# One ScalarE instruction for the exponentials of both heads of a chunk, in a fused attention and expert layer

## The edit

The exponentials of both heads of a chunk are one instruction over both banks of ST, which starts when both heads' scores are there. The counts of `probs_ready` go by one for a chunk, not two, and the wait for the banks of ST stands ahead of head 0 only.

```diff
@@ TensorE: score_chunk
-                wait(pe, S["probs_ready"], 2 * NC * s + 2 * i + a - 1)
+                if a == 0:
+                    wait(pe, S["probs_ready"], NC * s + i)
@@ TensorE: values_product
-                pe.wait_ge(S["probs_ready"], 2 * NC * s + 2 * i + 2)
+                pe.wait_ge(S["probs_ready"], NC * s + i + 1)
@@ ScalarE: exponentials
-                for a in range(2):
-                    act.wait_ge(S["scores"], 2 * NC * s + 2 * i + a + 1)
-                    fn(probs(s, i)[:, a, :], ST[:, a, 0:w], ACT.Exp).then_inc(S["probs_ready"], 1)
+                act.wait_ge(S["scores"], 2 * NC * s + 2 * i + 2)
+                fn(probs(s, i), ST[:, :, 0:w], ACT.Exp).then_inc(S["probs_ready"], 1)
@@ VectorE and GpSimd: add
-                dve.wait_ge(S["probs_ready"], 2 * NC * s + 2 * i + 2)
+                dve.wait_ge(S["probs_ready"], NC * s + i + 1)
-                pool.wait_ge(S["probs_ready"], 2 * NC * s + 2 * i + 2)
+                pool.wait_ge(S["probs_ready"], NC * s + i + 1)
```

## The program it belongs to

```python
q = _rmsnorm(q, q_rms_w)
k = _rmsnorm(k, k_rms_w)
gate = jax.nn.softplus(jnp.einsum('bthd,hd->bht', k, u_n) / math.sqrt(D))
bias = -dist[None, None] * omega_eff[None, :, None, None] * gate[:, :, None, :]
bias = jnp.where(causal[None, None], bias, -jnp.inf)
scores = jnp.einsum('bihd,bjhd->bhij', q, k) * scale + bias
attn = jax.nn.softmax(scores, axis=-1)
y = jnp.einsum('bhij,bjhd->bihd', attn, v).reshape(B, T, H * D)
return y @ Wproj
```

## The kernel as it stood

| | before |
|---|---|
| median of 3 runs | 857.14 us (848.4 to 857.24) |
| the profiled execution, its own time | 848.37 us |
| its span | 846.3 us |
| granted TensorE clock, mean | 0.929 |
| TensorE busy | 769.6 us, 91% |
| VectorE busy | 498.3 us, 59% |
| ScalarE busy | 454.8 us, 54% |
| GpSimd busy | 397.5 us, 47% |
| exponentials (L754), 384 instructions | 133.4 + 34.6 us |

### Profiler output for the unedited kernel

The page is one execution under the profiler, slowest core; times in us unless marked ns, Lnnn a source line. Parts: engine busy times, 40 slices in busy tenths (PEclk is TensorE's granted clock), DMA queues, the critical chain, the costliest instruction groups (busy, mean ns, idle before and its releaser), DMA issues.

```text
span 846.3 us, 11786 instructions
## 1 busy us (share of the span) xinstructions
PE 769.6 (91%) x3778; PEld 469.8 (56%) x3778; DVE 498.3 (59%) x1265; ACT 454.8 (54%) x909; POOL 397.5 (47%) x266
## 2 busy tenths in 40 slices
PE   2647899999999999999999999999999999999994
PEld 2433656565565656565655657565565657564542
DVE  6666566566666265765666363566667572666422
ACT  2323365665656356666656463665656563654450
POOL 1020257373645446473736346373636556374552
PEclk9957599999999699999999796999999996999995
DMA  5181532607080623516080803408080714316104
GB/s 147 30 195 22 115 77 46 141 18 173 8 176 14 141 51 76 116 43 142 17 171 12 171 20 77 108 16 175 8 177 15 163 27 109 77 37 145 21 4 106
DMA packets 42041, 71.60 MB, mean 85 GB/s; under 512 B 6747, under 2 KB 27995, under 8 KB 41980
## 3 DMA queue, kind: packets, MB, share of 16 engines
q1 hardware_dynamic: 35324, 66.00, 34.5%
q0 software_dynamic: 6144, 4.72, 3.3%
q10 hardware_dynamic: 512, 0.13, 0.1%
HBM read 14.17 MB, written 5.65 MB: 23 GB/s over the span
## 4 chain that ended last, share of the span: by engine, by line
PE 84%; DVE 8%; ACT 3%; DMA 2%; issue 2%; POOL 0%; ACTq 0%; DVEq 0%; SPq 0%; POOLq 0%
PE AV L464 18%; PE SM L431 12%; PE ST L446 8%; PE ST L447 8%; PE XB L401 7%; PE XB L362 5%; PE XB L363 4%; PE XB L364 4%; PE XB L409 4%; PE XB L473 4%; PE XB L508 3%; ACT KM L700 2%; PE ST L452 2%; PE XB L491 2%; DVE causal_scores L944 1%
## 5 line engine op out<-in xcount | busy, mean ns | idle before, releaser
L1242 POOL TENSOR_TENSOR prob_sums<-prob_sums,probs 128x1024 f32<-128x1024 f32 (+3 forms) x112 | 212.7, 1899 | 156.1 <-ACT probs L754 110.0
L754 ACT ACTIVATE probs<-ST 128x512 f32<-128x512 f32 (+3 forms) x320 | 133.4, 463 | 95.3 <-PE ST L452 59.5
L431 PE MATMUL SM<-KM,QM 96*128 96x512 f32 (+3 forms) x384 | 168.5, 444 | 13.9 <-DVE row_max L944 5.9
L944 DVE CUSTOM_DVE_ANT_0 causal_scores<-SM,causal_of_max 128x128 bf16<-128x128 f32 (+3 forms) x256 | 123.7, 489 | 68.6 <-PE SM L431 64.9
L431 PEld LDWEIGHTS SM<-KM,QM 96*128 96x128 f32 x384 | 72.6, 190 | 126.3 <-issue 44.2
L446 PE MATMUL ST<-cross 128*128 128x512 f32 (+3 forms) x384 | 141.0, 375 | 0.8 <-ACT prob_sums L754 0.6
L464 PE MATMUL AV<-probs,v 128*64 128x512 f32 (+3 forms) x640 | 136.3, 506 | 0.0
L447 PE MATMUL ST<-QM,KM 97*128 97x512 f32 (+3 forms) x384 | 133.9, 356 | 0.0
L947 DVE TENSOR_REDUCE row_max_halves<-SM 128x1 f32<-128x512 f32 x128 | 88.3, 690 | 47.7 <-PE SM L431 47.4
L446 PEld LDWEIGHTS ST<-cross 128*128 128x128 f32 x384 | 75.6, 197 | 33.8 <-issue 22.5
L1228 POOL DMA_INDIRECT residual_and_experts<-expert_rows,slot_token_pair x32 | 53.2, 1663 | 80.5 <-DMA residual_and_experts<-expert_rows,slot_token_pair 78.0
(11 more groups left out here) (138 smaller groups left out, 1255.7 us busy)
## 6 DMA issues: line engine op xcount, KB each, us to landing
cross<-qk_hi SPq DMA_DIRECT2D x64, 256.0 KB
cross<-qk_lo SPq DMA_DIRECT2D x64, 256.0 KB, 6.5
KM<-qk_hi SPq DMA_DIRECT2D x32, 256.0 KB, 4.0
QM<-qk_hi SPq DMA_DIRECT2D x32, 256.0 KB, 4.8
w_gate_up<-in_gup SPq DMA_DIRECT2D x16, 192.0 KB
w_raw<-in_w SPq DMA_DIRECT2D x16, 128.0 KB, 6.2
w_down<-in_dwn SPq DMA_DIRECT2D x16, 96.0 KB
token_table<-attn_out_T SPq DMA_DIRECT2D x1, 1280.0 KB, 5.7
```

Of the source, the lines that this page charges most:

```text
L431: mm(SM[:, g % 2, 0:w], QM[b][0:MROW, a, ib * P:(ib + 1) * P], KM[b][0:MROW, a, j0:j0 + w], start=True, stop=True).then_inc(S["max_scores" ...
L754: fn(probs(s, i)[:, a, :], ST[:, a, 0:w], ACT.Exp).then_inc(S["probs_ready"], 1)
L944: v.tensor_tensor_reduce(biased[:, g % 2, 0:w], SM[:, g % 2, 0:w], causal[:, CH - w:CH], 1.0, NEG, ALU.add, ALU.max, o).then_inc(S["max_ta ...
L1242: g_.tensor_tensor(sums, sums, probs(s, i), ALU.add).then_inc(S["sums_added"], 1)
```

## A guess before measuring

TensorE, busy 91% of the span, was taken to bound the loop. Late scores of 0.8 and 1.0 us, less about 0.1 us for a shorter last exponential, gave about +1.7 us: 858 us, range 849 to 863.

## On the chip

Slower: a run takes 1.6% more time than it did.

| | before | after |
|---|---|---|
| median of 4 runs | 856.9 us (848.4 to 857.24) | 869.09 us (864.21 to 874.46) |
| the profiled execution: span | 846.3 us | 872.4 us |
| granted TensorE clock, mean | 0.929 | 0.899 |
| TensorE busy | 769.6 us | 793.8 us |
| ScalarE busy | 454.8 us | 442.4 us |

The kernel became slower: the ratio is 1.016, with a 95% interval of 1.009 to 1.024. The profiled execution before (848.37 us) is the fastest of its four, the one after (874.46 us) the slowest of its four, so the two profiles lie further apart than the medians, which differ by 12.2 us. In a later comparison, on one chip, the kernel after took 866.25 us against 855.37, a ratio of 1.0125 (1.006 to 1.019).

What follows compares the result with a forecast made beforehand.

Steps and rivals of the forecast that it cites:

- the rest of the kernel stays put: Everything outside the late score places and the shorter last exponential: claimed unchanged, so nothing was added for it.
- the sum: Whole kernel: 0.8 us and 1.0 us of late scores, less about 0.1 us, so about +1.7 us.
- late scores in the last steps: Last pair: TensorE's next scores wait for the exponentials; two full-width places (0.8 us), about four narrower ones (1.0 us).
- the saving on ScalarE: Exponentials: 192 fewer instructions save little; two of 512 columns take 1.08 us together, one over 1024 takes 1.06.
- the middle steps have room: Middle pair: exponentials end near 306.97, not 306.54; scores are overwritten at 309.70, 2.7 us to spare, nothing lost.
- One place with scores of the full 512 columns: Last pair: next scores start at 812.1 in place of 811.72, 0.4 us late, with about 0.2 us to TensorE's restart.
- The other places: One more full-width place, 0.4 us late, and about four narrower ones waiting for the second head's share, 0.25 us each.
- The rival that did not come: All four off-diagonal chunks of all 16 pairs lose overlap: 64 x 0.4 = 26 us, 883 us; no own chance given.

## Review

### Why the prediction was wrong

The prediction was 858 us, in a range of 849 to 863, with 10% for slower by over 1%. The kernel took 869.09 us against 856.9.

**The main cause: TensorE's clock.** The loop of 16 steps has stretches in which TensorE's granted clock is 0.50 (1.2 GHz), mostly for 13.7 us, and the kernel after had more of them: 8 in its profiled execution against 4 before. Each cost about 6.0 us (a step took 51.4 us in place of 45.3 to 45.4), and the last one after, 17.1 us long, 7.6 us. These two executions are the slowest after and the fastest before; the difference of the medians, 12.2 us, is worth about two stretches (an estimate, 12.2 / 6.0). Each stretch began 2.7 to 3.3 us after the start of one block of work, the eight products for the gate of the keys, which work on two columns each. With this block cut into two groups of four, one of them earlier, and the same work, no such stretch was left in the loop: the kernel before took 827.47 us and the kernel after 826.11. All of the loss went with the stretches; the 1.4 us between these two is within the spread of their runs.

**The step that failed** is "the rest of the kernel stays put": the sum counted 1.7 us of late scores in the last steps and put everything else at nothing. It knew waits and durations only, and took TensorE's clock as given, where the profiles show 4 low stretches before and 8 after. The profile before had shown the clock's dips, and three earlier runs had lain between 848.4 and 857.24 us; the prediction used that spread as noise, and as a bound for the range. It is not noise around one value (with the gate's products cut in two, four runs of the kernel before lay within 1.1 us): it is the number of low stretches, and a change can move it. Nothing in the sum could say which way. (From 857.14 us, the median it had, the sum gives 858.8 us; the 858 us is a little less.)

**How the change moved it.** The low stretches come in series, in steps that follow one another. Within a series the falls of the clock are 51.20 us apart in either kernel, while a step with a stretch takes 51.37 us, so each one brings the fall closer to the block's start, by 0.14 to 0.22 us up to the end of the loop; the closest was 2.7 us. Between two series lie three ordinary steps, those without a stretch, and the falls on either side of them are 187.7 us apart in both kernels. An ordinary step is 0.09 us shorter after (45.32 against 45.41 us), so the distance won back between two series was 0.34 and 0.38 us after against 0.10 and 0.16 before. The kernel after came into a series at a distance of 3.22 us and stayed for four steps; the kernel before came in at 2.99 and stayed for two. That this is the reason for the higher count agrees with the traces, and the sensitivity is shown: three short mask products more in each step brought the kernel after from 866.25 to 853.05 us. The length of the ordinary step alone was not isolated, since these products lengthened only the slow steps, and the number in a single execution varies (8 and 6 in two profiles of the kernel after). That the block must be cut, and not only moved, was not tested apart.

**The 0.09 us.** The prediction held the saving on ScalarE for worthless in the middle steps. It was small but there. Laid side by side from the gate's products on, an ordinary step of the two kernels runs alike, within 0.03 us, up to one place: between the two halves of the query projection TensorE waits for a spare bank. The profile names VectorE as the one that frees it (L934), behind its copy of the values (L931). From the timeline of the kernel before:

```profile
366.26 1.06 ACT L754 ACTIVATE probs<-ST 128x512 f32<-128x512 f32 x2
367.47 2.38 POOL L1242 TENSOR_TENSOR prob_sums<-prob_sums,probs 128x1024 f32<-128x1024 f32 x1 [3.75 <-ACT probs L754]
...
375.24 2.36 POOL L1208 TENSOR_TENSOR qk_lo<-qk,qk_hi 128x1024 f32<-128x1024 f32 x1
376.12 1.52 DVE L877 SCALAR_TENSOR_TENSOR gate_work<-gate_work 128x16 f32<-128x16 f32 x1 [0.15 <-DVE v L931]
...
379.47 0.69 DVE L931 COPY v<-XB 128x512 f32<-128x512 f32 x1
379.85 0.40 PE L364 MATMUL XB<-xn_hi,w_hi 128*128 128x512 f32 x1
380.27 0.19 PEld L362 LDWEIGHTS XB<-xn_hi,w_lo 128*128 128x128 f32 x1 [0.45 <-DVEq L934]
380.27 0.51 PE L362 MATMUL XB<-xn_hi,w_lo 128*128 128x512 f32 x1
```

and from that of the kernel after:

```profile
281.60 1.00 ACT L754 ACTIVATE probs<-ST 128x1024 f32<-128x1024 f32 x1
282.74 2.38 POOL L1242 TENSOR_TENSOR prob_sums<-prob_sums,probs 128x1024 f32<-128x1024 f32 x1 [3.34 <-ACT probs L754]
...
290.51 2.38 POOL L1208 TENSOR_TENSOR qk_lo<-qk,qk_hi 128x1024 f32<-128x1024 f32 x1
291.45 1.47 DVE L877 SCALAR_TENSOR_TENSOR gate_work<-gate_work 128x16 f32<-128x16 f32 x1 [0.15 <-DVE v L931]
...
294.75 0.68 DVE L931 COPY v<-XB 128x512 f32<-128x512 f32 x1
295.20 0.39 PE L364 MATMUL XB<-xn_hi,w_hi 128*128 128x512 f32 x1
295.55 0.19 PEld L362 LDWEIGHTS XB<-xn_hi,w_lo 128*128 128x128 f32 x1 [0.39 <-DVEq L934]
295.55 0.50 PE L362 MATMUL XB<-xn_hi,w_lo 128*128 128x512 f32 x1
```

From the last product of the first half to the first of the second it is 0.35 us in place of 0.42. The saving comes in by a detour. The one exponential takes 1.00 us in place of 1.06, and GpSimd's addition waits for it. GpSimd then has work without a gap up to its product of `qk_lo` (L1208), and VectorE's small gate instruction (L877) ends 0.04 us behind that product, at 377.64 before and 292.92 after. So it takes 1.52 us in place of 1.47, and VectorE's copy and the bank follow. In all ordinary steps of the loop it took 1.52 to 1.56 us before, 1.45 to 1.47 after, and 1.51 to 1.58 with two exponentials but all waits of the change, whose ordinary step of 45.40 us is that of the kernel before. The 0.07 us at this place are most of the 0.09; this is read from the traces, and no run changed it alone.

**Right in kind: the middle steps have room.** The lost overlap was said to be covered by TensorE's other products. It was: in a middle step the one instruction ended at 313.10 and the scores were overwritten at 315.75, 2.65 us later, and with all waits of the change but two instructions the ordinary step stayed at 45.40 us.

**Right in kind, a little too large: the end.** The last steps, where little work stands between, were to lose 1.7 us, and the last two lost 1.0 (35.36 and 21.94 us became 35.72 and 22.58). One place with scores of the full 512 columns lost 0.25 us, not 0.4, as TensorE restarted 0.06 us after the exponential's end (837.48, then 837.54) and not 0.2 us after it. The distance of 0.2 us stands in the trace of the kernel before (811.50 to 811.72), but TensorE did not wait for the exponentials there: its values products ran from 810.71 to 811.79, over its next scores at 811.72. The other places were not compared one by one. By one profile each, the waits alone cost 1.6 us in these two steps; the one instruction, 1.02 us against 1.08 for two, gave 0.6 back.

**The rival that did not come:** lost overlap in each of the four chunks without a mask of every step, at 883 us. The kernel did get slower, but not by that: the ordinary step became shorter.

### What to carry to other kernels

Look at the granted clock beside the busy share before summing waits. A busy share of 91% that stays the same while the busy time of the same instructions grows (here by 24.2 us) is a slower clock, and no wait shows it. A block of products over very few columns counts as busy and may still be what the clock falls after; cutting it in two around full-width products was worth 29 us here, while the change that was being judged is worth about 1 us either way without the low stretches. And when the runs of a kernel spread by 1%, find out what they differ in before taking a small change's effect from them.

### What the runs showed of the hardware

The clock fell while TensorE was busy without a gap: in the kernel after, 7.0 of 7.0 us before the fall at 379.0, the last 3.2 us of them with the gate's two-column products and what followed. The Trainium skill, "TensorE: Matmul & The Clock Gate", section "HAM oscillation — how this bites in real kernels", gives as the rule that idle gaps of TensorE must be kept short. In this trace there was no gap before the fall, and cutting the two-column products into two groups ended the falls in the loop. The Trainium skill's same page, section "What's actually happening", names two levels for the idle and the busy state, 1.2 and 2.4 GHz; the trace agrees, with 0.50 inside the low stretches and 1.00 outside.

The clock also stayed low through a stretch in which TensorE was busy all the time (13.60 of 13.60 us from 379.0 on).

One exponential over two banks of PSUM (128x1024) took 1.02 us, and two of 512 columns back to back 1.08 us, though one of them alone takes 0.59: the two overlap by about 0.1 us.
